# An expert product turned round: weights stationary, tokens moving, the gate moved to the last eviction

**Profile.** One profiled execution on the slowest core, in us unless ns is written; L12 is line 12 of the kernel. 1 busy time (PEld: TensorE's weight loads), 2 busy tenths in 40 slices (PEclk: granted clock), 3 DMA queues, 4 the chain that ended last, 5 costly groups with the idle time before them and its releaser, 6 DMA issues.

```text
span 874.5 us, 25317 instructions
## 1 busy us (share of the span) xinstructions
PE 760.9 (87%) x5408; PEld 465.6 (53%) x5409; DVE 601.7 (69%) x2068; ACT 438.8 (50%) x1097; POOL 540.6 (62%) x495
## 2 busy tenths in 40 slices
PE   4698889885567788999999999999999999999991
PEld 4454545454223455555665666666666656656660
DVE  8568888887989555676666666667666766776650
ACT  3565465554595344454454544445455544544430
POOL 1567777777000438666766666766767667667762
PEclk9899899897555899999999999999999999999995
DMA  6612222222000768999999989999899899998883
GB/s 202 206 55 96 77 76 85 91 81 88 26 1 5 223 158 192 223 195 256 215 206 227 232 203 212 224 232 214 200 217 257 208 244 223 206 212 186 155 147 49
DMA packets 84708, 144.37 MB, mean 165 GB/s; under 512 B 8864, under 2 KB 41632, under 8 KB 84672
## 3 DMA queue, kind: packets, MB, share of 16 engines
q0 software_dynamic: 38272, 97.20, 52.2%
q1 hardware_dynamic: 46400, 46.76, 16.1%
HBM read 94.32 MB, written 49.61 MB: 165 GB/s over the span
## 4 chain that ended last, share of the span: by engine, by line
PE 49%; issue 5%; DMA 5%; ACT 2%; DVEq 1%; DVE 1%; ACTq 1%; POOLq 0%; POOL 0%
PE bank L661 26%; PE bank L770 6%; DMA out_rows<-cstage,s_i 3%; PE bank L801 3%; PE bank L802 3%; PE bank L806 3%; PE bank L805 3%; PE bank L803 3%; PE bank L791 2%; ACT wsp L562 2%; DMA xg<-table,g_i 1%; DVEq L320 0%; DVE wsp L1140 0%; DVE guT L1163 0%; ACTq L562 0%
## 5 line engine op out<-in xcount | busy, mean ns | idle before, releaser
L475 POOL DMA_INDIRECT out_rows<-cstage,s_i x148 | 240.1, 1622 | 137.1 <-ACT s_i L570 61.3
L661 PE MATMUL bank<-wsp,xT 128*128 x1776 | 314.1, 327 | 6.0 <-issue 5.8
L661 PEld LDWEIGHTS bank<-wsp,xT 128*128 128x128 f16 x1776 | 168.1, 98 | 103.8 <-issue 8.9
L462 POOL DMA_INDIRECT xg<-table,g_i x152 | 151.7, 998 | 115.4 <-DVE g_i L1133 59.5
L1174 DVE SCALAR_TENSOR_TENSOR th<-sil,gw,bank 128x192 f32<-128x192 f32 x148 | 61.0, 412 | 187.9 <-ACT sil L577 180.9
L577 ACT ACTIVATE sil<-bank 128x192 f32<-128x192 f32 x148 | 48.4, 327 | 162.2 <-PE bank L661 160.7
L1147 DVE COPY xT<-bank 128x1024 f16<-128x1024 f16 x150 | 102.4, 683 | 9.4 <-PE bank L770 9.4
L582 ACT ACTIVATE guhl<-th 128x192 bf16<-128x192 f32 x148 | 53.6, 362 | 109.8 <-DVE th L1174 108.6
L569 ACT ACTIVATE cstage<-bank 128x512 f32<-128x512 f32 x148 | 87.1, 589 | 33.9 <-PE bank L806 33.8
L770 PE MATMUL bank<-id_h,xg 128*128 128x128 f16 x1200 | 92.3, 220 | 13.5 <-DMA xg<-table,g_i 13.5
L1140 DVE TENSOR_TENSOR wsp<-wst,wsp (+1 forms) x160 | 99.0, 684 | 0.1
(11 more groups left out here) (230 smaller groups left out, 1110.8 us busy)
## 6 DMA issues: line engine op xcount, KB each, us to landing
wst<-in_L_ffn_w SPq DMA_DIRECT2D x32, 384.0 KB
wst<-in_L_ffn_v SPq DMA_DIRECT2D x32, 384.0 KB
wst<-in_L_ffn_w SPq DMA_DIRECT2D x32, 256.0 KB
wst<-in_L_ffn_w SPq DMA_DIRECT2D x64, 128.0 KB
cstage<-in_ctx SPq DMA_DIRECT2D x4, 1024.0 KB, 7.1
xg<-table,g_i POOLq DMA_INDIRECT x152, 4.8
out_rows<-cstage,s_i POOLq DMA_INDIRECT x148
xg<-in_x,from_i POOLq DMA_INDIRECT x22, 4.0
```

Source lines behind the costliest of these rows:

```text
L462: pool.indirect_dma_start(hrow_w[:, r], None, table, bass.IndirectOffsetOnAxis(ap=g_i[:, r:r + 1], axis=0))\
L475: pool.indirect_dma_start(out, bass.IndirectOffsetOnAxis(ap=s_i[:, r:r + 1], axis=0), ysb[:, r], None, compute_op=ALU.add).then_inc(s_add[ ...
L661: mm_ = pe.matmul(dst, lhs[:, (part * KD + k) * P:(part * KD + k + 1) * P], weights(w, k), start=first and k == 0 and (part, w) == (0, 0), ...
```

**Starting point.**

| what | value |
|---|---|
| time, median of 3 runs | 877.82 us (876.63 to 879.81) |
| profiled execution: its time, its span | 876.29 us, 874.5 us |
| busy over the span: TensorE, VectorE, ScalarE, GpSimd | 760.9, 601.7, 438.8, 540.6 us |
| busy from 650 to 700 us: TensorE, VectorE, ScalarE, GpSimd | 50.00, 35.50, 26.06, 36.44 us |
| granted TensorE clock from 650 to 700 us, share of full speed | 1.00 |
| mean busy share of the DMA engines from 650 to 700 us | 0.94 |

**Task.**

```
x = x + tanh(g_xattn) * xattn(layernorm(x))      # 4 experts of vocabulary, one per token
x = x + tanh(g_ffn)   * moe(layernorm(x))
def moe(x):                                      # 2048 tokens x 512, E = 32, K = 8, F = 192
    scores  = softmax(x @ wg.T)
    weights, idx = top_k(scores, 8); weights /= weights.sum()
    for each (token, expert) pair, sorted by expert:
        h = silu(x @ w1[e]) * (x @ v1[e])        # 512 -> 192, twice
        out[token] += (h @ w2[e]) * weight       # 192 -> 512
```

**Modification.** The up product takes the weights as the stationary operand and the transposed tokens as the moving one, in three pieces of 128 output features, so that its result is already transposed. The third piece holds the last 64 features of w1 and of v1, one under the other. The three transposes of the hidden values and the copy that follows them go; the down product moves from tile t-2 to t-1. The gate is no longer a factor of the hidden product but the scale of the down product's eviction, and it is computed after the low parts. The product and the low parts become two instructions each on 128 columns. The weights of an expert lie in memory as one array in the order of use, prepared on the host, and come in one transfer instead of five.

```diff
+        sil = sb("sil", [P, 2, P])
+        hid = th[:, :].rearrange("p (t m n) -> p t m n", t=2, n=P)
...
-        th_ = [tg, bank[7][:, :].bitcast(BF16)]
+        up_ = [bank[n][:, 0:3 * P].rearrange("p (m n) -> p m n", n=P) for n in (2, 3)]
...
             def weights(e, stage):
-                st13 = wst[:, stage, 0:KD * GU].rearrange("p (k n) -> p k n", k=KD)
-                at = KD * GU
-                sp.dma_start(st13[:, :, 0:F], w1[dyn(e, 1)].rearrange("a (k p) f -> p (a k) f", p=P)).then_inc(s_win, 16)
-                sp.dma_start(st13[:, :, F:GU], v1[dyn(e, 1)].rearrange("a (k p) f -> p (a k) f", p=P)).then_inc(s_win, 16)
-                sp.dma_start(wst[:, stage, at:at + D], w2[dyn(e, 1), 0:P].rearrange("a f d -> (a f) d")).then_inc(s_win, 16)
-                for h in range(2):
-                    sp.dma_start(wst[h * F2:(h + 1) * F2, stage, at + D:at + 2 * D],
-                                 w2[dyn(e, 1), P:F].rearrange("a f d -> (a f) d")).then_inc(s_win, 16)
+                sp.dma_start(wst[:, stage], wexp[dyn(e, 1)].rearrange("a p n -> (a p) n")).then_inc(s_win, 16)
...
                     act.wait_ge(s_add[t.mod(4)], t.uses(4) * 16)
-                act.activation(ysb[:, t.mod(4)], py[t.mod(2)][:, :], ACT.Copy).then_inc(s_y, 1)
+                act.wait_ge(s_gw, t.plus(1).n)
+                act.activation(ysb[:, t.mod(4)], py[t.mod(2)][:, :], ACT.Copy, scale=gw[:, t.mod(4):t.mod(4) + 1]).then_inc(s_y, 1)
...
                     act.wait_ge(s_mu, t.plus(1).n)
                     at_least(act, s_a, t.n)
-                    act.activation(sil[:, :], pu[t.mod(2)][:, 0:F], ACT.Silu).then_inc(s_sil, 1)
+                    act.activation(sil[:, :, :], up_[t.mod(2)][:, 0:3:2], ACT.Silu).then_inc(s_sil, 1)
                     split(0)
 
                     act.wait_ge(s_a, t.plus(1).n)
-                    at_least(act, s_hx, t.plus(-1).n)
-                    act.activation(hhl[:, t.mod(2), 0:F], hid[:, t.mod(2)], ACT.Copy).then_inc(s_hh, 1)
+                    at_least(act, s_md, t.plus(-1).n)
+                    act.activation(hhl[:, t.mod(2), 0:2 * P], hid[:, t.mod(2)].rearrange("p m n -> p (m n)"), ACT.Copy).then_inc(s_hh, 1)
...
                 pe.wait_ge(s_wlo, e * WPART + WPART)
                 at_least(pe, s_a, t.plus(-1).n)
                 w = weights_of(e)
-                three(pu[b][:, 0:GU], hT[:, b], lambda part, k: w(P, part, k * GU, GU), True, True).then_inc(s_mu, 1)
-
-            def transpose_hid(t):
+                x_ = lambda part, k: hT[:, b, (part * KD + k) * P:(part * KD + k + 1) * P]
+                for m in range(3):
+                    for k in range(KD):
+                        high, low = (w(P, part, k * GU + m * P, P) for part in (0, 1))
+                        pe.matmul(up_[b][:, m], high, x_(0, k), start=k == 0, stop=False)
+                        pe.matmul(up_[b][:, m], high, x_(1, k), start=False, stop=False)
+                        last = pe.matmul(up_[b][:, m], low, x_(0, k), start=False, stop=k == KD - 1)
+                last.then_inc(s_mu, 1)
+
+            def down(t, e):
                 b = t.mod(2)
                 pe.wait_ge(s_hl, t.plus(1).n)
-                at_least(pe, s_hxe, t.plus(-1).n)
-                for c in range(3):
-                    last = pe.transpose(th_[b][:, c * P:(c + 1) * P], hhl[:, b, c * P:(c + 1) * P], id_b[:, :])
-                last.then_inc(s_hx, 1)
-
-            def down(t, e):
-                b = t.mod(2)
-                pe.wait_ge(s_hxe, t.plus(1).n)
                 at_least(pe, s_y, t.plus(-1).n)
                 w = weights_of(e)
                 w2_ = lambda rows, part, c: w(rows, part, KD * GU + c * D, D)
-                a, c, lo = (hidT[:, b, n * P:(n + 1) * P] for n in range(3))
+                a, c, lo = (hhl[:, b, n * P:(n + 1) * P] for n in range(3))
                 pe.matmul(py[b][:, :], a, w2_(P, 0, 0), start=True, stop=False)
                 pe.matmul(py[b][:, :], a, w2_(P, 1, 0), start=False, stop=False)
...
             def m_step(t, word, k):
                 up(t, field(word, k))
                 transpose_h(t.plus(2))
-                if t.i is not None or t.n >= 2:
-                    down(t.plus(-2), field(word, (4, 5, 0, 1)[k]))
                 if t.i is not None or t.n >= 1:
-                    transpose_hid(t.plus(-1))
+                    down(t.plus(-1), field(word, (5, 0, 1, 2)[k]))
...
@@ -1146,21 +1136,16 @@
                 at_least(dve, s_mu, t.plus(-1).n)
                 dve.tensor_copy(hT[:, b], tp[b]).then_inc(s_hte, 1)
 
-                dve.wait_ge(s_hrow[t.mod(4)], (t.uses(4) + 1) * 16)
-                at_least(dve, s_a, t.plus(-1).n)
+            def gate_out(t):
+                r = t.mod(4)
+                dve.wait_ge(s_hrow[r], (t.uses(4) + 1) * 16)
+                at_least(dve, s_y, t.plus(-3).n)
                 at_least(dve, s_gw, t.n)
                 dve.scalar_tensor_tensor(gw_all[:, :], iota_f[:, 0:E], t_exp[:, dyn(t.n, 1)],
                                          hrow_w[:, t.mod(4), D:ROW // 2].bitcast(F32), ALU.is_equal, ALU.mult,
-                                         accum_out=gw[:, b:b + 1]).then_inc(s_gw, 1)
-
-                r = t.mod(4)
+                                         accum_out=gw[:, r:r + 1]).then_inc(s_gw, 1)
+
                 dve.tensor_copy(g_i[:, r:r + 1], m_row[:, dyn(t.plus(4).n, 1)]).then_inc(s_gi, 1)
...
-            def hidT_out(t):
-                b = t.mod(2)
-                dve.wait_ge(s_hx, t.plus(1).n)
-                at_least(dve, s_md, t.plus(-1).n)
-                dve.tensor_copy(hidT[:, b], th_[b][:, 0:3 * P]).then_inc(s_hxe, 1)
 
             def m_step(t, word, k):
                 def part(t, split):
@@ -1168,17 +1153,16 @@
                     b = t.mod(2)
                     n = t.plus(1).n
 
-                    dve.wait_ge(s_gw, n)
                     dve.wait_ge(s_sil, n)
                     dve.wait_ge(s_mu, n)
-                    dve.scalar_tensor_tensor(hid[:, b], sil[:, :], gw[:, b:b + 1], pu[b][:, F:GU], ALU.mult, ALU.mult).then_inc(s_a, 1)
+                    dve.tensor_tensor(hid[:, b, 0], sil[:, 0], up_[b][:, 1], ALU.mult)
+                    dve.tensor_tensor(hid[0:F2, b, 1], sil[0:F2, 1], up_[b][F2:P, 2], ALU.mult).then_inc(s_a, 1)
                     hT_out(t.plus(2))
 
                     dve.wait_ge(s_hh, n)
-                    dve.tensor_tensor(hhl[:, b, F:F + F2], hid[:, b, P:F], hhl[:, b, P:F], ALU.subtract)
-                    dve.tensor_tensor(hhl[:, b, F + F2:3 * P], hid[:, b, 0:P], hhl[:, b, 0:P], ALU.subtract).then_inc(s_hl, 1)
-                    if t.i is not None or t.n >= 1:
-                        hidT_out(t.plus(-1))
+                    dve.tensor_tensor(hhl[:, b, 2 * P:3 * P], hid[:, b, 0], hhl[:, b, 0:P], ALU.subtract)
+                    dve.tensor_tensor(hhl[F2:P, b, P:2 * P], hid[0:F2, b, 1], hhl[0:F2, b, P:2 * P], ALU.subtract).then_inc(s_hl, 1)
+                    gate_out(t.plus(2))
                     for c in range(WPART):
...
             for n in range(WPART):
                 split_low(0, n)
+            alone(s, dve.memset(hid[:, :, 1], 0.0))
+            dve.sem_inc(s_hz, 1)
...
+def laid_out(w1, v1, w2):
+
+    w, v = (a.reshape(E, KD, P, F) for a in (w1, v1))
+    up = np.concatenate([w[..., 0:P], v[..., 0:P], w[..., P:F], v[..., P:F]], axis=3)
+    up = up.transpose(0, 2, 1, 3).reshape(E, P, KD * GU)
+    rest = w2[:, P:F]
+    return np.ascontiguousarray(np.concatenate([up, w2[:, 0:P], np.concatenate([rest, rest], axis=1)], axis=2))
```

More of the change, by code:

```diff
@@ L80, in at_least, with program @@
         eng.wait_ge(sem, value)
-def program(nc, x, itok, ctx4, g_x, g_f, wg, w1, v1, w2, out):
+def program(nc, x, itok, ctx4, g_x, g_f, wg, wexp, out):
     table = nc.dram_tensor("table", (NR, ROW // 2), U32).ap()
@@ L226, in program @@
         hrow = hrow_w[:, :, :].bitcast(FP16)
-        gw = sb("gw", [P, 2])
+        gw = sb("gw", [P, 4])
         gw_all = sb("gw_all", [P, E])
         hT = xT
-        sil = sb("sil", [P, F])
-        hid = th[:, 0:2 * F].rearrange("p (t f) -> p t f", t=2)
+        sil = sb("sil", [P, 2, P])
+        hid = th[:, :].rearrange("p (t m n) -> p t m n", t=2, n=P)
         hhl = guhl
-        hidT = guT[:, 0:6 * P].rearrange("p (t n) -> p t n", t=2)
         ysb = cstage[:, :, :, :].rearrange("p s c d -> p (s c) d")
@@ L269, in program @@
         s_gw, s_htx, s_hte, s_mu = sem("slot_gate hT_done hT_ready mu_done")
-        s_sil, s_a, s_hh, s_hl, s_hx, s_hxe, s_md, s_y = sem("silu_done hid_done hid_high hid_low hidT_done hidT_ready md_done y_ready")
+        s_hz = sem("hid_zeroed")
+        s_sil, s_a, s_hh, s_hl, s_md, s_y = sem("silu_done hid_done hid_high hid_low md_done y_ready")
         s_add = sem("added0 added1 added2 added3")
@@ L353, in weights @@
             def weights(e, stage):
-                st13 = wst[:, stage, 0:KD * GU].rearrange("p (k n) -> p k n", k=KD)
-                at = KD * GU
```

(30 more changed lines are left out.)

**Predicted.** The prediction took TensorE to set the pace in the expert loop. It summed 878 - 22 + 12 = 868, rounded down a little for the lighter VectorE to 867 us, range 846 to 888.

**Effect.** New time over old: 1.1757, so slower.

The changed kernel takes 1031.3 us (median of 4 runs, 1030.7 to 1032.94) against 878.82 us before, measured beside it. The ratio is 1.1757 with a 95% interval of 1.1728 to 1.1785: 152 us slower, where 11 us faster was forecast.

What follows compares the result with a forecast made beforehand.

Steps and rivals of the forecast that it cites:

- 36 loads and matmuls of 128 columns at 55 ns each: In the up product of each tile: 36 load-and-matmul pairs at the row transposes' 55 ns, 1.98 us against 1.96 us before.
- The rival named in the prediction: Up product: TensorE cannot issue register-address loads at 55 ns; at 65 ns, 0.21 us more per tile, 909 us; slower 0.24.
- the three hidden transposes go and save 0.17 us a tile: TensorE's step per tile: the three transposes of the hidden values, 0.17 us, disappear.
- The 12 us of waiting for the low parts of the hidden values: Down product, one step behind its up product: TensorE waits 0.4 us in each of 31 tiles splitting an expert's weights, 12 us.
- The gain of 22 us: Expert loop: 0.15 us less TensorE time per tile, times 148 tiles, 22 us, all on the path.

**Why the prediction was wrong.**

- **Main cause.** The kernel after is 152 us slower because its up product issues 36 weight loads per tile, 24 of them behind an instruction that computes the load's address in a register, and TensorE runs dry behind those. The up product takes 3.04 us instead of 1.96 us in the tiles read closely, and 2.99 us instead of 2.00 us on average, 146 us over the 148 tiles. With the addresses fixed and nothing else changed (every tile reads the first expert's weights) the same 36 loads and matmuls take 2.01 us and the kernel 935.85 us instead of 1031.3 us. With 12 register instructions per tile in place of 24 the up product takes 2.01 us too and the kernel 930.61 us; with 24 at other places it takes 1033.13 us. The 57 us that the fixed addresses leave above the kernel before are other waits, which come on the path when the up product is quick; they stand below.

- **The step that failed: 36 loads and matmuls of 128 columns at 55 ns each, priced by the row transposes.** The transposes are the same load and the same 128 columns, but their addresses are constants. The weights' address depends on the tile's expert. Measured were 84 ns a piece. A register instruction lasts 46 ns in the trace, and where two or all of three loads have one, the load behind it comes 0.12 us after the load ahead of it. Three loads and matmuls of 128 columns cover 0.17 us: one such address hides under them, two (0.25 us per triple) do not. In the kernel before the moving operand had 384 or 512 columns, 163 or 217 ns a matmul, so as many addresses per matmul cost nothing. Its trace already showed the price once, where the down product began after a wait:

```profile
601.34 0.10 PEld L801 LDWEIGHTS bank<-wsp,guT 128*128 128x128 bf16 x1 [0.15 <-issue]
601.47 0.10 PEld L802 LDWEIGHTS bank<-wsp,guT 128*128 128x128 bf16 x1
```

  The second load comes 0.13 us behind the first, where the row transposes' stand 0.055 us apart. Here a 217 ns matmul covered it.

- **A step that the prediction did not have: the turn of the loop.** Once in four tiles TensorE's sequencer reads the experts of the next four. In the kernel before this costs the turn next to nothing (1.70 us between two up products at a turn, 1.69 us elsewhere, medians); in the kernel after the turn takes 2.57 us instead of 1.52 us, 38 us over 36 turns. With 24 register instructions at other places it takes 2.66 us; with fixed addresses 1.88 us instead of 1.53 us, and with the gate freed and the down product back at t-2 besides, 1.73 us. So most of the pause goes with the register instructions. That it is the sequencer's lost lead over the matmuls is read from the traces; no run changed the turn alone.

- **The rival named in the prediction**, that TensorE cannot issue loads with a register address at 55 ns, was this mechanism, with 65 ns a piece and 909 us, at a chance of 0.24 for slower. The size was a guess; at the measured 84 ns the same sum, 36 x 84 ns = 3.02 us less the old 1.96 us and the 0.17 us of transposes saved, gives 0.89 us a tile and 132 us.

- **A second reading that a run ruled out** is that a stream of loads and 128-column matmuls cannot go faster, whatever the address. The Trainium skill, in "TensorE: Matmul & The Clock Gate", section "Back-to-back issue gap", gives about 81 ns a matmul for such a stream at 128 columns and about 56 ns for the isolated gap. The 84 ns of the kernel after look like the first figure. The run with fixed addresses, 36 in a row at 56 ns with a fresh load each, does not agree with it as a limit and fits the second.

- **That the three hidden transposes go and save 0.17 us a tile** was right: down product and row transposes take 1.52 us, and within a round nothing stands between them and the next up product. These 25 us were lost again at the turns of the loop, beside the 1.08 us that the up product grew.

- **The 12 us of waiting for the low parts of the hidden values in the tiles that split weights** (0.4 us in each of 31 tiles) came out as 1.3 us in the kernel after, because the up product, 1.08 us longer, gives VectorE and ScalarE the time to catch up. For the case it was made for the estimate was too small: with the up product at 2.01 us and nothing else changed TensorE waited 46 us for the low parts between 420 and 900 us alone. A large part of it has a cause that the prediction overlooked in the diff: the gate's new wait for the eviction four tiles before, which holds VectorE up to 1.1 us in those tiles (24 waits, 27.4 us). A column of its own for each tile's gate, so that nothing waits there, alone brought the kernel with fixed addresses from 935.85 to 884.44 us, the down product back at t-2, with four buffers for the hidden values, alone to 896.61 us, and both to 873.96 us.

- **The gain of 22 us** (0.15 us of TensorE in each of 148 tiles) was too high even for the turned product at full pace. With fixed addresses, a free gate and the down product at t-2, an undisturbed step takes 3.54 us (row transposes at 440.94 and 444.48 us) against 3.65 us, 16 us over the loop, but the kernel is only 0.5% faster than before. The traces show where most of it may have gone, and no run separates the shares. TensorE's waits for gathered rows were 14.5 us there and 5.8 us before; the DMA engines had been busy 0.94 of the time from 650 to 700 us in the kernel before, and the prediction had no term for them. After the longest of these waits, 3.9 us, TensorE's granted clock was 0.50 from 328 to 334 us, the lower level of 1.2 GHz, where in the kernel before it was 1.00 from 320 to 345 us. And the up product's loads waited 16.0 us (25 times) for VectorE's product, which no load did in the kernel before.

**What to carry to other kernels.**

Cutting a matmul into narrower ones multiplies the instructions that feed it, and the ones that compute addresses count too. Before pricing a loop by another loop's pace, look whether both have constant addresses, count the distinct register addresses per tile and set them against the time that the matmuls between them cover: here 0.12 us each against 0.055 us per 128 columns. Look also at what the loop's turn costs an engine whose sequencer has no lead over it. When a change makes the busiest engine quicker, its partners' slack shrinks with it, and waits that cost nothing before (a buffer freed by an eviction, a consumer one step nearer) come on the path together.

**What the runs showed that was not expected.**

- Register address instructions are free up to a point and then are not: with 0 and 12 per tile the up product took 2.01 us, with 24 it took 2.99 us on average.
- TensorE sustains a fresh 128x128 load for every 128 columns at 56 ns, over 36 in a row, although each load is recorded with about 0.1 us: loads and matmuls overlap fully when nothing delays their issue.
- TensorE is shown busy 47 of 50 us in the kernel after (47.06 from 700 to 750 us), because each matmul is recorded with 0.22 us and they overlap; the pauses show only in the distance from start to start.
- A named releaser need not be the cause. 22 of the 37 pauses at the loop's turn are put down to VectorE's row copy, but at the turn that ended at 737.57 us that copy had ended at 736.57 us; the sequencer's read of the expert word had started at 735.7 us and took 0.92 us.
